# Gathering each row of edges once and multiplying by edge weights on ScalarE in a five-layer graph network

**Trace summary.** How to read it: one execution, slowest core, us unless ns; L and a number is a source line. 1 busy time by engine, 2 the same in 40 slices (tenths; PEclk the granted TensorE clock), 3 DMA queues, 4 the chain that set the end, 5 groups by cost and what they waited for, 6 DMA issues and landing times.

```text
span 13355.1 us, 125380 instructions
## 1 busy us (share of the span) xinstructions
PE 4888.1 (37%) x21827; PEld 4684.2 (35%) x21827; DVE 5387.1 (40%) x23724; ACT 159.0 (1%) x324; POOL 10047.9 (75%) x11144
## 2 busy tenths in 40 slices
PE   3333333333333333333333323333333434343333
PEld 3333333333333333333333323333333333333333
DVE  4433333333333333333333344444444433333334
ACT  0000000000000000000000000000000000000000
POOL 7777777777777777777777767777777677777776
PEclk5555555555555555555555555555555555555555
DMA  2111111111111111111111111111111111111111
GB/s 58 26 26 26 26 26 26 37 26 26 26 26 26 31 30 28 26 26 26 26 26 26 26 34 26 26 26 26 26 26 26 34 26 26 26 26 26 26 26 31
DMA packets 367942, 373.86 MB, mean 28 GB/s; under 512 B 183492, under 2 KB 199115, under 8 KB 366872
## 3 DMA queue, kind: packets, MB, share of 16 engines
q0 software_dynamic: 333184, 341.98, 11.7%
q1 hardware_dynamic: 33542, 23.26, 0.6%
q10 hardware_dynamic: 1170, 8.13, 0.2%
HBM read 352.45 MB, written 23.25 MB: 28 GB/s over the span
## 4 chain that ended last, share of the span: by engine, by line
POOL 74%; issue 22%; POOLq 2%; DVE 1%; PE 1%; DMA 0%; DVEq 0%; ACT 0%; SPq 0%; ACTq 0%
POOL msg L359 73%; POOL index L343 1%; POOLq L357 1%; PE sums L459 0%; POOLq L358 0%; POOLq L343 0%; PE sums L530 0%; DMA msg<-table,index 0%; POOLq L351 0%; DVE nodes L920 0%; DVE sum_f L906 0%; DVE sum_f L913 0%; POOLq L348 0%; DVE nodes L848 0%; SPq L241 0%
## 5 line engine op out<-in xcount | busy, mean ns | idle before, releaser
L359 POOL DMA_INDIRECT msg<-table,index x8328 | 7884.1, 947 | 2466.6 <-issue 2465.4
L459 PE MATMUL sums<-msg,hot 128*128 128x64 f32 (+1 forms) x20820 | 4619.8, 422 | 8198.6 <-DMA msg<-table,index 6638.3
L459 PEld LDWEIGHTS sums<-msg,hot 128*128 128x128 f32 x20820 | 4492.8, 332 | 8339.1 <-issue 8000.2
L826 DVE TENSOR_SCALAR hot<-iota_p,edge_c 128x128 f32<-128x128 f32 x10410 | 4202.7, 404 | 0.2
L848 DVE TENSOR_TENSOR nodes<-nodes,sums 128x64 f32 x10410 | 2225.6, 214 | 1593.0 <-issue 1146.2
L820 DVE COPY edge_c<-edge_t 128x32 f32 (+1 forms) x655 | 120.9, 185 | 5819.1 <-PE sums L459 5787.7
L359 POOL DMA_INDIRECT msg<-in_x,index x2082 | 1973.5, 948 | 616.1 <-issue 614.9
L845 DVE TENSOR_TENSOR degree<-degree,sums 128x1 f32 x2082 | 308.6, 148 | 368.2 <-issue 224.3
L343 POOL CAST index<-src_t 128x16 int32 (+1 forms) x524 | 121.0, 231 | 94.6 <-DMA table<-nodes 93.1
L558 ACT ACTIVATE nodes<-zero 128x7936 f32<-128x7936 f32 x4 | 27.3, 6817 | 5112.1 <-DVE nodes L879 2662.8
L394 POOL TENSOR_TENSOR mean<-nodes,rstd 128x256 f32 (+1 forms) x62 | 37.8, 612 | 64.1 <-PE stage L522 34.9
(11 more groups left out here) (106 smaller groups left out, 423.8 us busy)
## 6 DMA issues: line engine op xcount, KB each, us to landing
msg<-table,index POOLq DMA_INDIRECT x8328, 2.4
msg<-in_x,index POOLq DMA_INDIRECT x2082, 2.4
table<-nodes ACTq DMA_DIRECT2D x2, 1536.0 KB, 5.3
table<-nodes SPq DMA_DIRECT2D x2, 1536.0 KB, 5.1
table<-nodes ACTq DMA_DIRECT2D x2, 1280.0 KB, 6.3
table<-nodes SPq DMA_DIRECT2D x2, 1280.0 KB, 5.1
table<-nodes ACTq DMA_DIRECT2D x2, 768.0 KB, 6.2
table<-nodes SPq DMA_DIRECT2D x2, 768.0 KB, 4.4
```

What stands on the lines that cost most here:

```text
L359: pool.indirect_dma_start(msg[:, q * CH + j, 0:D], None, table[layer], bass.IndirectOffsetOnAxis(index[:, q % IDX, j:j + 1], axis=0)).then ...
L459: mm = nc.tensor.matmul(sums[k][:, j % GROUP * width:(j % GROUP + 1) * width], hot[:, j, :], msg[:, q * CH + j, 0:width], start=True, stop ...
L826: h = nc.vector.tensor_scalar(hot[:, j % AHEAD, :], iota_p[:, :], c[:, 0:1], c[:, 1:2], ALU.is_equal, ALU.mult)
```

**Timings so far.**

| what | value |
|---|---|
| time, median of 3 runs | 13356.01 us (13354.83 to 13356.24) |
| profiled execution: time, span | 13356.9 us, 13355.1 us |
| GpSimd (POOL) busy | 10047.9 us, 75% |
| VectorE (DVE) busy | 5387.1 us, 40% |
| TensorE (PE) busy | 4888.1 us, 37% |
| ScalarE (ACT) busy | 159.0 us, 1% |
| TensorE's granted clock | 0.504 of full speed |

**Reference program.**

```python
def reference(x, src, dst, edge_weight, W_self1, W_neigh1, b1, W_self2, W_neigh2, b2):
    # x (15625, 64) f32; 250,000 edges (src, dst sorted by dst, edge_weight)
    def light(x):                                   # three layers
        acc = x
        h = x
        for _ in range(3):
            h = segment_sum(edge_weight[:, None] * h[src], dst, num_segments=15625)
            acc = acc + h
        return acc / 4
    def sage_conv(h, W_self, W_neigh, b):
        agg = segment_sum(h[src], dst, num_segments=15625)
        deg = segment_sum(ones_like(dst), dst, num_segments=15625)
        return h @ W_self + (agg / maximum(deg, 1.0)[:, None]) @ W_neigh + b
    x = layernorm(x + light(x))
    h = relu(sage_conv(x, W_self1, W_neigh1, b1))
    h = sage_conv(h, W_self2, W_neigh2, b2)
    return layernorm(x + h)
```

**Modification.**

- Each row is gathered once: 1954 gathers a layer. The ring has 256 places and lies, for the weighted layers, partly over the memory that held x. The 1954 rows serve 2076 items, 122 of them the second use of a row.
- The items are in the order of their blocks. TensorE takes the place of an item's row in the ring, and the number of chunks that must have landed, from packed words that it loads into registers: twelve for a chunk of sixteen items. VectorE unpacks four block numbers from one word.
- In the three weighted layers ScalarE multiplies each landed row in the ring by its weights, in place, and then signals the chunk; in the last two SyncE relays the signal.
- The one-hots have no weights any more and are made four at a time.
- The target lists of the items are picked by 17 indirect DMAs in the first layer, where one picked those of the extras. The stores of the first two layers move from ScalarE's queue to SyncE's.

```diff
+BLOCKS = -(-N // P)
+EXTRAS = BLOCKS - 1
+ITEMS = ROWS + EXTRAS
 CH = 16
-EXTRAS, HEAD = 128, 128
-ITEMS = ROWS + EXTRAS
-CHUNKS = ITEMS // CH
-TAIL = ITEMS - CHUNKS * CH
+RCHUNKS = ROWS // CH
+RTAIL = ROWS - RCHUNKS * CH
+ICHUNKS = ITEMS // CH
+ITAIL = ITEMS - ICHUNKS * CH
 RSETS = -(-ROWS // P)
 SETS = -(-ITEMS // P)
 SLOTS = SETS * P
-RING = 128
+RING = 256
 RCH = RING // CH
+SEMS = 8
+OFFSET = RING // 2
 IDX = 4
 GROUP, BANKS = 4, 4
 AHEAD = GROUP * BANKS
-GROUPS = CHUNKS * (CH // GROUP) + 1
-LOADS = 4
+GROUPS = ITEMS // GROUP
+BITS = 7
 COUNT_P, COUNT_F = 125, E // 125
-STARTS = EXTRAS + 1
-EXTRAS_AT = 6
+TABLES_AT = 4
+BEHIND = -(-(RING - EXTRAS - GROUP + 1) // GROUP) - 1
...
+        WIDE = G * D
+        BETWEEN = RING * (D + 1) - WIDE
+        arena = sb("arena", [P, 4 * WIDE + BETWEEN])
+        xnodes = arena[:, 0:WIDE].rearrange("p (g d) -> p g d", d=D)
+        nodes = arena[:, WIDE + BETWEEN:].rearrange("p (l g d) -> p l g d", l=3, d=D)
+        ring_light = arena[:, 0:WIDE + BETWEEN]
+        ring_sage = arena[:, WIDE:2 * WIDE + BETWEEN]
...
+            def relay(layer, c, q, n=CH):
+                sp.wait_ge(landed[q], (c - q) * (16 * CH // SEMS) + (layer * used(q) + 16 * CH) if n == CH else (layer + 1) * used(q))
+                sp.sem_inc(rows_landed, 1)
+
+            sp.wait_ge(bounds_known, 1)
             for l in range(LAYERS):
+                if l >= LIGHT:
+                    with sp.Fori(0, RCHUNKS // SEMS) as turn:
+                        for q in range(SEMS):
+                            relay(l, turn * SEMS + q, q)
+                    for c in range(RCHUNKS // SEMS * SEMS, RCHUNKS):
+                        relay(l, c, c % SEMS)
+                    relay(l, RCHUNKS, RCHUNKS % SEMS, n=RTAIL)
...
             def gather_chunk(layer, c, q, first=False, n=CH):
 
-                pool.wait_ge(idx_ready, c + (layer * (CHUNKS + 1) + 1))
+                ring = (ring_light if layer < LIGHT else ring_sage).rearrange("p (r d) -> p r d", d=D + 1)
+                at = q % SEMS
+                pool.wait_ge(idx_ready, c + (layer * (RCHUNKS + 1) + 1))
                 if n == CH and not (first and q < IDX - 1):
-                    before = (q + 1 - IDX) % RCH
-                    pool.wait_ge(landed[before], (c + 1 - IDX - before) * (16 * CH // RCH) + (layer * used(before) + 16 * CH))
+                    before = (at + 1 - IDX) % SEMS
+                    pool.wait_ge(landed[before], (c + 1 - IDX - before) * (16 * CH // SEMS) + (layer * used(before) + 16 * CH))
                 if n == CH:
                     index_chunk(layer, c + 1, q + 1)
                 for j in range(n):
                     if j % GROUP == 0:
                         if not first:
-                            pool.wait_ge(bank_done, c * (CH // GROUP) + (layer * GROUPS + j // GROUP + 1 - RING // GROUP))
+                            pool.wait_ge(bank_done, c * (CH // GROUP) + (layer * GROUPS + j // GROUP - BEHIND))
                         pool.sem_inc(paced, 1)
-                    pool.indirect_dma_start(msg[:, q * CH + j, 0:D], None, table[layer],
+                    pool.indirect_dma_start(ring[:, (q * CH + OFFSET + j) % RING, 0:D], None, table[layer],
                                             bass.IndirectOffsetOnAxis(index[:, q % IDX, j:j + 1], axis=0)
-                                            ).then_inc(landed[q], 16)
+                                            ).then_inc(landed[at], 16)
+
+            def pick_items():
+
+                pool.wait_ge(edges_out, 32)
+                pool.wait_ge(rows_set, 1)
+                pool.sem_inc(paced, 1)
+                for k in range(SETS):
+                    pool.indirect_dma_start(picked[k // 4][:, k % 4, :], None, targets,
+                                            bass.IndirectOffsetOnAxis(row_of[:, k:k + 1], axis=0)).then_inc(picked_in[k // 4], 16)
...
+                if l == LIGHT:
+                    pool.memset(ring_sage.rearrange("p (r d) -> p r d", d=D + 1)[:, :, D:D + 1], 1.0).then_inc(ones_set, 1)
...
+                    if l == 0 and q == TABLES_AT:
+                        pick_items()
+                    if l == 0 and q == (RING - OFFSET) // CH:
+                        pool.wait_ge(total_set, 1)
...
+            def sum_chunk(layer, width, c, n=CH, sage=False):
+
+                ring = ring_sage if sage else ring_light
+                words = nc.values_load_multi_w_load_instructions(
+                    row_regs[0:1, bass.ds(c * (CH // GROUP * 3), n // GROUP * 3)], engines=[mybir.EngineType.PE],
+                    min_val=0, max_val=(1 << 30) - 1,
+                    skip_runtime_bounds_check_because="a count of chunks, or two places of fifteen bits, by construction")[1]
+                for k in range(n // GROUP):
+                    need, first, second = words[3 * k:3 * k + 3]
+                    pe.wait_ge(rows_landed, (need & 127) + layer * (RCHUNKS + 1))
+                    pe.wait_ge(added, c * CH + (layer * ITEMS + (k + 1) * GROUP))
+                    pe.wait_ge(hots_ready, c * (CH // GROUP) + (layer * GROUPS + k + 1))
+                    for j in range(GROUP):
+                        two = second if j // 2 else first
+                        place = nc.s_assert_within(two >> 15 if j % 2 else two & 32767, 0, (RING - 1) * (D + 1),
+                                                   skip_runtime_bounds_check_because="a place of the ring, by construction")
+                        mm = nc.tensor.matmul(sums[k][:, j * width:(j + 1) * width], hot[:, k * GROUP + j, :],
+                                              ring[:, bass.ds(place, width)], start=True, stop=True)
+                    mm.then_inc(bank_done, 1)
 
             def sum_layer(layer, width):
 
-                with pe.Fori(0, CHUNKS // RCH) as turn:
-                    for q in range(RCH):
-                        sum_chunk(layer, width, turn * RCH + q, q)
-                for c in range(CHUNKS // RCH * RCH, CHUNKS):
-                    sum_chunk(layer, width, c, c % RCH)
-                sum_chunk(layer, width, CHUNKS, CHUNKS % RCH, n=TAIL)
+                with pe.Fori(0, ICHUNKS) as c:
+                    sum_chunk(layer, width, c)
+                sum_chunk(layer, width, ICHUNKS, n=ITAIL)
...
+            def weigh_chunk(layer, c, q, n=CH):
+
+                ring = ring_light.rearrange("p (r d) -> p r d", d=D + 1)
+                at = q % SEMS
+                nc.scalar.activation(weight_c[:, q % 2, :], weight_t[:, bass.ds(c * CH, CH)], ACT.Copy).then_inc(weights_in, 1)
+                act.wait_ge(weights_in, c + (layer * (RCHUNKS + 1) + 1))
+                act.wait_ge(landed[at], (c - at) * (16 * CH // SEMS) + (layer * used(at) + 16 * CH) if n == CH else (layer + 1) * used(at))
+                for j in range(n):
+                    m = ring[:, (q * CH + OFFSET + j) % RING, 0:D]
+                    w = nc.scalar.activation(m, m, ACT.Copy, scale=weight_c[:, q % 2, j:j + 1])
+                w.then_inc(rows_landed, 1)
+
+            def weigh_chunks(layer):
+                act.wait_ge(rows_landed, layer * (RCHUNKS + 1))
+                with act.Fori(0, RCHUNKS // RCH) as turn:
+                    for q in range(RCH):
+                        weigh_chunk(layer, turn * RCH + q, q)
+                for c in range(RCHUNKS // RCH * RCH, RCHUNKS):
+                    weigh_chunk(layer, c, c % RCH)
+                weigh_chunk(layer, RCHUNKS, RCHUNKS % RCH, n=RTAIL)
...
+            link(nc.vector.tensor_tensor(before_begin, starts[:, 1:EXTRAS + 1].unsqueeze(2).to_broadcast([P, EXTRAS, RSETS]),
+                                         rows[:, 1, :, P - 1].unsqueeze(1).to_broadcast([P, EXTRAS, RSETS]), ALU.is_gt))
+            nc.vector.tensor_reduce(count[:, 0:EXTRAS], before_begin, AX.X, ALU.add).then_inc(counted, 1)
             dve.wait_ge(item_set, 2)
...
+            nc.vector.tensor_copy(item_f, item_i[:, :])
+            link(nc.vector.tensor_scalar(item_at[:, :], starts[:, 1:EXTRAS + 1], 1.0 / P, 0.5 / P, ALU.mult, ALU.add))
+            dve.wait_ge(rows_known, 1)
+            link(nc.vector.tensor_tensor(item_at[:, :], item_at[:, :], stage[0][:, 0:EXTRAS], ALU.add))
+            wide = [P, SETS, EXTRAS]
+            link(nc.vector.tensor_tensor(begun, item_at[:, :].unsqueeze(1).to_broadcast(wide),
+                                         item_f.unsqueeze(2).to_broadcast(wide), ALU.is_le))
+            link(nc.vector.tensor_reduce(block_f[:, :], begun, AX.X, ALU.add))
+            link(nc.vector.tensor_tensor(row_f[:, :], item_f, block_f[:, :], ALU.subtract))
+            link(nc.vector.tensor_scalar(row_of[:, :], row_f[:, :], float(ROWS - 1), None, ALU.min))
+            dve.sem_inc(rows_set, 1)
...
             def columns(layer, chunk, h):
-                nc.vector.tensor_copy(edge_c[:, h, :, :], edge_t[:, bass.ds(chunk * CH, CH), :]).then_inc(cols_in, 1)
-                dve.wait_ge(cols_in, chunk + (layer * (CHUNKS + 1) + 1))
-
```

(180 more changed lines are left out.)

267 lines of the change are left out of this document (103 added, 164 removed).

**Effect.** Run time went down by 5.6%.

The changed kernel takes 12602.14 us (median of 8 runs, 12601.17 to 12603.24) against 13355.67 us for the kernel before beside it (13354.83 to 13356.74). The ratio is 0.9436, 95% interval 0.9426 to 0.9446. The profiled execution has a span of 12600.0 us against 13355.1, so 755.1 us went.

What follows compares the result with a forecast made beforehand. GpSimd's issue of the gathers was taken to bound nearly the whole kernel: 13356 - 802 (fewer gathers) + 20 (target lists) + 10 (layer ends) = 12584 us, range 12545 to 12680.

Steps and rivals of the forecast that it cites:

- What bounds the kernel: Whole kernel: GpSimd's issue of gathers bounds nearly all, 72.8% of the chain of waits plus 22.2% issue, 1.2525 us per gather.
- The size of the gain: Five layers: 640 fewer gathers take off 802 us; 16 added gathers of target lists cost 20 us in the first.
- The ends of the layers: Each layer's end: the last chunk also passes through ScalarE, allowed 2 us a layer, 10 us in all.
- Whether the rest hides: Within each chunk: work of ScalarE, VectorE and TensorE for 16 items hides if it fits in 15 gathers, 18.8 us.
- register work: TensorE, each chunk: twelve register loads some 3 us, about eighty register operations at up to 0.1 us 8 more.
- the rival in which TensorE's sequencer needs over 22 us: TensorE, each chunk: register work above 22 us stalls GpSimd on the full ring, about 14500 us; slower given 0.10.

**Why the prediction was right.**

**What bounds the kernel.** The prediction said that GpSimd's issue of the gathers sets the pace, 1.25 us for each, and that the end moves with their number. That is shown. The changed kernel issues 1954 gathers a layer instead of 2082, and took 12602.14 us instead of 13355.67. With 122 useless gathers a layer put back into it, and nothing else altered, it took 13369.37 us, no different from the kernel before beside it (ratio 1.0001). With 122 gathers a layer left out of the kernel before, and nothing else altered, it took 12606.25 us, a ratio of 0.943 to the kernel before beside it (0.9414 to 0.9446), and the whole change has 0.9436. A gather is worth 1.251 us in the one and 1.249 us in the other.

**The size of the gain.** The prediction took off 640 gathers at 1.2525 us (802 us) and added 16 at 1.25 us (20 us) for the lists of targets: -782 us. The stretches of gathers in the two profiles differ by -783.4 us.

**The ends of the layers: the term that was too small.** The prediction allowed 2 us a layer, 10 us in all, for the rows' way through ScalarE. The gaps between a layer's last gather and the next layer's first (or the kernel's end) grew by 28.3 us. The 18.3 us above the allowance are the 18 us between the 12584 forecast and the 12602 measured. The growth has two parts:

- 12.1 us are ScalarE's. The prediction had priced one activation at 384 ns or less and allowed 2 us, in all five layers, though only the three weighted ones pass through ScalarE. There a chunk is signalled only when all of its sixteen rows are weighed, which takes 3.93 us, so TensorE starts some 4 us later in each of three layers. With the weighing taken away each of those gaps shrank by 4.0 to 4.1 us and the profiled execution took 12589.66 us instead of 12601.77.
- 16.2 us are not ScalarE's, and the prediction had no term for them. By the timelines they are VectorE's chain of additions, each of which waits for the one before: 24 items are left at a layer's end instead of 18. Behind the five layers that chain takes 13.5, 13.5, 13.9, 16.8 and 13.9 us where the kernel before had 11.4, 11.4, 10.4, 12.0 and 10.1, and that is 16.3 us more. The unpacked block numbers do not lengthen it. With them the additions of a group start 0.53 us apart instead of 0.43 (behind the second layer), but from one group's last addition to the next one's first are 0.47 us instead of 1.36, since no four numbers have to be loaded there; over all five ends an item takes 0.60 us and took 0.61. So it is the six more items. No kernel changed their number, and this part is read from the timelines, not tested.

**Whether the rest hides: right, by a flawed estimate.** The prediction put TensorE at 15 us for a chunk of sixteen items against 18.8 us for its gathers: 3.68 us for sixteen matmuls, and 11 us for register work. The 3.68 us was a piece of the chain of waits with 16 records, and a product of these 32-bit numbers leaves two records (the changed kernel has 20760 for 10380 items). In the timeline of the kernel before, the run that starts there is the whole chunk:

```profile
5257.73 7.08 PE L459 MATMUL sums<-msg,hot 128*128 128x64 f32 x32 [12.80 <-DMA msg<-table,index]
```

So sixteen items take 7.1 us. The register work was in turn put too high; its 0.1 us for an operation stood on no row. With 7.1 us and its own 11 us the sum would have been some 18 us, at the edge of the 18.8: that the two errors went opposite ways was luck. The changed kernel shows the true pace once, at the start, when several chunks of rows have landed and nothing but the items' own work holds TensorE up. TensorE in the first layer:

```profile
173.11 1.89 PE L513 MATMUL sums<-arena,hot 128*128 x8 [1.43 <-DVE arena L902]
175.28 1.96 PE L513 MATMUL sums<-arena,hot 128*128 x8 [0.28 <-issue]
177.54 1.97 PE L513 MATMUL sums<-arena,hot 128*128 x8 [0.30 <-DVE arena L902]
...
193.85 1.84 PE L513 MATMUL sums<-arena,hot 128*128 x8 [1.25 <-DVE arena L902]
...
214.54 1.83 PE L513 MATMUL sums<-arena,hot 128*128 x8 [1.30 <-DVE arena L902]
```

From 173.11 to 193.85 and on to 214.54 pass two chunks each, 10.4 us a chunk, of which 7.1 us are products, and what ends TensorE's waits there is mostly VectorE's addition. So products, twelve register loads and unpacked places together fit into 18.8 us with 8 us to spare, and the rival in which TensorE's sequencer needs over 22 us was far off.

**What did not matter.** With the one-hots made one at a time again VectorE was busy 6062 us instead of 4164, and the kernel had the same ratio to before within the noise, 0.9434 (0.9418 to 0.945). ScalarE's 1438 us of weighing cost 12 us. The order of the items and the deeper ring gain nothing by themselves, for with the useless gathers put back the whole gain was gone; they are what lets a row be gathered once and used twice.

**What to carry to other kernels.**

Where one engine issues at a fixed interval and nothing releases it late, count its instructions: here the gain was the number removed times the interval, and work moved to the other engines was free, since each finished its share within the time of the slowest. Then go to the ends of the stages, where nothing hides: there write out the chain behind the last transfer, with the size of the unit in which each engine signals (here a chunk of sixteen rows, 3.93 us) and the items left. In reading a row of matmuls, first find how many records the trace has for one product of the source, and take the whole run from the timeline, not a piece of the chain of waits.

**What the runs showed of the hardware.**

- VectorE seems to hold up GpSimd with some operations and not with others. In both kernels the first index copy behind layers one and two takes over 6 us instead of 0.2. Timeline of the changed kernel behind the second layer:

```profile
5004.29 8.42 DVE L931 TENSOR_TENSOR arena<-arena 128x7936 f32<-128x7936 f32 x1 [0.17 <-DVE arena L902]
5006.50 6.53 POOL L379 CAST index<-src_t 128x16 int32<-128x16 uint16 x2 [21.69 <-DMA table<-arena]
5012.93 0.17 DVE L879 CAST edge_c<-dst_t 128x16 f32<-128x16 bf16 x1 [0.21 <-DVE arena L931]
```

  Of the two copies in the row the first runs from 5006.50 to 5012.77 by the chain of waits, and VectorE's addition of two tiles in SBUF ends at 5012.71. The Trainium skill, page "GPSIMD Engine Reference", section "1. Specifications", states that GpSimd's SBUF interfaces are shared with VectorE, with contention from VectorE instructions in a 2-port mode or with two SBUF inputs; by that rule this addition is such an instruction, and the trace agrees. The copies' 6 us stand in each of two gaps, in both kernels, and no run took them away, so the cause is not tested here.
- The one-hots, one input of which lies in PSUM, do not do that: 2414 us more of them left the gather at 948 ns, no higher than in the other kernels of the same batch (948 to 949).
- A gather of 128 rows costs GpSimd 0.947 us busy and 0.296 us issue, whether 64 numbers land in a ring that others read or in a tile that nothing reads, and lands 2.4 us after its issue. The Trainium skill, page "DMA: Bandwidth & Descriptors", section "Latency and other measured facts", gives about 1 us for the first byte of a transfer that GpSimd issues; no row here shows a first byte alone.
